# Causal attention in 32-row tiles: each head's score products on its own quarter of TensorE's rows

## The chip, the cores and the metric

The kernel runs on 8 cores of one Trainium2 chip. Each core computes the output rows it owns from the tokens up to them; the cores do not talk to each other. The metric is the time on the device, in microseconds, of the slowest core.

## What is computed

The reference takes 2,048 tokens of 128 channels and applies a feed-forward part with local attention (two layers), then causal attention, then the same feed-forward part again, each with a residual. The change touches the causal attention alone, 16 heads of 8 channels:

```
qkv = x @ W_attn + b_attn
q, k = apply_p_rope(q, positions, D), apply_p_rope(k, positions, D)      # D = 8, H = 16
attn = jnp.einsum('bhqd,bhkd->bhqk', q, k) / scale
attn = jnp.where(causal_mask, attn, jnp.finfo(attn.dtype).min)
y = jnp.einsum('bhqk,bhkd->bhqd', jax.nn.softmax(attn, axis=-1), v)
return y.transpose(0, 2, 1, 3).reshape(B, T, C) @ W_proj + b_proj
```

## The kernel before

The program is three blocks written out by hand, engine by engine, with semaphores: `ffn_block` for all 16 token tiles (128 tokens each), `causal_block`, and `ffn_block` for the 3 tiles that the core owns (`OWN`, 384 queries, `QW`). Each engine runs its list in order. `S[...]` are semaphores; `past` is a wait for a count.

In `causal_block` a head takes a slot of 32 rows (`SLOT`): 8 channels in high and low parts, a row for the negated maximum of its query, and zeros. Four heads (`HG`) make a group of 128 rows, and there are four groups (`NG`). `kT` holds the turned keys of all groups, [128 rows, group, 2048 keys]. A product of one head has to leave out the other three heads of its group. Before, this was done with the queries: `qmT` (for the maxima) and `qT` (for the scores) held each group's turned queries four times, each copy multiplied on ACT by a column of `own`, which is 1 on the rows of one head and 0 elsewhere. The products then ran over all 128 rows.

The work of the block is in two passes over the keys. The **maxima** pass (`max_unit`, L1588, on DVE `unit_max`, L1404) finds the largest score of every query: 192 units, each one head, one own query tile and up to 512 keys; TensorE writes a PSUM bank, and DVE reduces it. The units whose keys reach the own tiles (part 3, 48 of them) are followed by a second product, L1592, that adds the causal mask in the same bank (`K.identb` times `cmask`, bf16, 128x128). The first 48 units (group 0) run ahead of the key steps over six banks, interleaved with the turning of keys (L1537) and with ACT's copies of what was turned: L1455 for keys, L1458 for the four masked copies of the queries. The other 144 units use two banks in turn, so that a unit waits until DVE has reduced the last but one.

The **score** pass has 64 key steps, `KEY_STEPS`: for each group, 16 key tiles. A step has two `score_pair`s of two heads each (L1603, keys as rows of the output, 384 queries as columns; the last three key tiles, `OWN0` on, have fewer columns and a mask product L1606 after each), an exponential on ACT for each pair (L1496, into `pr`), and `weigh` of the step before (L1620, four heads in four column tiles of 32 that run side by side). `lay_out` puts four maxima units in each of steps 0 to 8, three in each of steps 9 to 44 and none after. The list of TensorE in a step is: units, pair 0, units, pair 1, units, `weigh`, units. `qT` of the next group is copied on ACT at key tile 14 by `out_q` (L1486), and for group 0 ahead of the first step.

Of the kernel before, what the change touches and what calls it, by code (L numbers as in the profile page):

```python
# [23 lines left out]
P = 128  # L24
# [30 lines left out]
NG = 4  # L55
# [1155 lines left out]
def causal_block(nc, K, S, dram, after):  # L1211
# [5 lines left out]
    with ExitStack() as stack:  # L1217
# [9 lines left out]
        qmT = sb("qmT", [P, NG, HG, QW], F32R)  # L1227
        qT = sb("qT", [P, 2, HG, QW], F32R)
        own = sb("own", [P, HG])
# [35 lines left out]
        def _(sp):  # L1265
# [7 lines left out]
            sp.dma_start(own[:, :], dram["own"]).then_inc(S["c_in"], 16)  # L1273
# [4 lines left out]
        def _(pool):  # L1278
# [7 lines left out]
            pool.wait_ge(S["c_in"], 16 * 8)  # L1286
# [17 lines left out]
        def _(dve):  # L1304
            ln_vector(dve, nc, K, S, 2)
            ln_apply(dve, nc.vector, K, S, 2)
            dve.wait_ge(S["c_in"], 16 * 8)
# [136 lines left out]
        def _(act):  # L1444
            ln_scalar(act, nc, K, S, 2)

            def out_turned(t):
# [3 lines left out]
                if kind == "y":  # L1451
                    past(act, S["c_qkv"], t - 1)
                    nc.scalar.copy(yT[t % 2], src).then_inc(S["c_turned"], 1)
                elif kind == "k":
                    nc.scalar.copy(kT[:, which, 512 * GO[k]:512 * (GO[k] + 1)], src).then_inc(S["c_turned"], 1)  # L1455
                else:
                    for h in range(HG):
                        copied = nc.scalar.activation(qmT[:, which, h], src[:, 0:QW], ACT.Identity, scale=own[:, h:h + 1])  # L1458
                    copied.then_inc(S["c_turned"], 1)
# [21 lines left out]
            def out_q(n, heads):  # L1481
# [3 lines left out]
                for h in heads:  # L1485
                    nc.scalar.activation(qT[:, n % 2, h], ps[:, MISC, 0:QW], ACT.Identity,  # L1486
                                         scale=own[:, h:h + 1]).then_inc(S["c_q"], 1)
# [17 lines left out]
            out_q(0, range(HG))  # L1505
            for s, (n, kt) in enumerate(KEY_STEPS):
                for pair in range(2):
                    exps(n, kt, pair)
                    if MISC_AT[s] and MISC_AT[s][0] == "q":
                        out_q(MISC_AT[s][1], (2 * pair, 2 * pair + 1))  # L1510
# [4 lines left out]
        def _(pe):  # L1515
# [44 lines left out]
            def misc_free(kind, n):  # L1560

                k = MISC_ORDER.index((kind, n))
                if k:
# [5 lines left out]
                    else:  # L1569
                        pe.wait_ge(S["c_q"], HG * (m + 1))  # L1570
# [9 lines left out]
            def max_unit(unit):  # L1580
# [7 lines left out]
                mm = nc.tensor.matmul(out[:, 0:width], qmT[:, n, h, P * j:P * (j + 1)],  # L1588
                                      kT[:, n, 512 * part:512 * part + width], start=True, stop=not last,
# [6 lines left out]
            def score_pair(n, kt, pair):  # L1596
# [4 lines left out]
                for a in range(2):  # L1601
                    out = ps[:, 2 * (unit % 2) + a, :]
                    mm = nc.tensor.matmul(out[:, off:QW], kT[:, n, P * kt:P * (kt + 1)], qT[:, n % 2, 2 * pair + a, off:],  # L1603
# [60 lines left out]
            for s, (n, kt) in enumerate(KEY_STEPS):  # L1664
# [3 lines left out]
                if kt == 0:  # L1668
                    pe.wait_ge(S["c_q"], HG * (n + 1))
# [46 lines left out]
def constants(core):  # L1716
# [20 lines left out]
    def local_mask(first):  # L1737
# [3 lines left out]
        for i in range(first, NT):  # L1741
# [17 lines left out]
            "own": (r // SLOT == np.arange(HG)[None, :]).astype(f), "rope2_c": by_tile(c2),  # L1759
# [33 lines left out]
```

## Time and profile before

| | |
|---|---|
| median of 3 runs | 880.78 us (880.13 to 881.42) |
| profiled execution: span of the slowest core | 877.2 us |
| the same, all cores | 869.9 to 877.2 us |
| PE busy, share of the span | 687.6 us, 78% |
| PE weight loads (PEld) | 465.4 us, 53% |
| DVE | 649.8 us, 74% |
| ACT | 481.4 us, 55% |
| POOL | 274.1 us, 31% |

The median of the runs lies 3.6 us above the profiled span; what is summed from the trace is summed against the span. Times in the trace are microseconds from the span's start. PE's products are pipelined and the ends of their rows are modelled, so a share of busy time on PE says less than the distance between two starts. PEclk is the clock that was granted to TensorE, as a share of 2.4 GHz; at any moment it is 1.0 (2.4 GHz) or 0.5 (1.2 GHz).

### The profile page before, as it was taken

The page shows a single profiled execution, that of the slowest core. Times are in us where ns is not written, and L with a number is a line of the kernel's source. Part 1 is how long each engine was busy: PE and PEld are TensorE (multiplying, and loading weights), DVE is VectorE, ACT ScalarE, POOL GpSimd, SP SyncE. Part 2 cuts the span into 40 slices and gives each one's busy share as a digit, 9 for nine tenths or more (in the row PEclk, how much of TensorE's full clock was granted, in tenths as well). Part 3 has the DMA queues.
Part 4 walks back from the last instruction along what each step waited for, and adds up shares of the span by engine and source line. Part 5 has one row for each costly group of instructions (what it writes and reads, how often), then busy time and mean ns, then how long its engine had stood idle before and what let it go on. Part 6 is the DMA issues. An engine that isn't in the chain of part 4 may idle for free. (4 is left out here: it accounts for less than half of the span.)

```text
span 877.2 us, 15009 instructions; the slowest of 8 cores (869.9 to 877.2 us)
## 1 busy us (share of the span) xinstructions
PE 687.6 (78%) x5301; PEld 465.4 (53%) x5301; DVE 649.8 (74%) x1656; ACT 481.4 (55%) x1189; POOL 274.1 (31%) x161
## 2 busy tenths in 40 slices
PE   3787767678999778777879567599999996567675
PEld 1335656567564357666765365355555543354363
DVE  2599999996558999999866779777778503942943
ACT  1547666567437376566574225455665682463452
POOL 0482767762002647767420221000000001330330
PEclk9798798979999888878799877989999996786777
DMA  7103121211000021211110130000000000211100
GB/s 211 44 1 87 50 74 50 73 50 50 13 20 5 0 74 50 72 51 50 55 44 1 22 120 1 0 1 1 1 2 1 1 1 1 81 34 34 49 25 10
DMA packets 27019, 33.06 MB, mean 38 GB/s; under 512 B 8424, under 2 KB 15808, under 8 KB 26688
## 3 DMA queue, kind: packets, MB, share of 16 engines
q1 hardware_dynamic: 26944, 32.09, 12.9%
q8 instruction: 43, 0.70, 0.3%
q14 instruction: 32, 0.26, 0.1%
HBM read 11.96 MB, written 0.20 MB: 14 GB/s over the span
## 5 line engine op out<-in xcount | busy, mean ns | idle before, releaser
L822 ACT ACTIVATE sS<-sS,mx 128x128 f32<-128x128 f32 x304 | 118.2, 392 | 75.9 <-DVE mx L583 75.7
L1404 DVE TENSOR_REDUCE c_mparts<-c_ps 128x1 f32<-128x512 f32 (+2 forms) x192 | 118.7, 654 | 35.9 <-PE c_ps L1588 20.1
L1496 ACT ACTIVATE c_pr<-c_ps 128x768 f32<-128x768 f32 (+2 forms) x128 | 93.4, 771 | 55.9 <-PE c_ps L1603 47.9
L335 POOL TENSOR_TENSOR sS<-sS,rinv 128x512 f32<-128x512 f32 x38 | 58.6, 1542 | 135.5 <-DVE rinv L590 135.5
L327 POOL TENSOR_TENSOR qk<-qk,ss 128x1024 f32<-128x1024 f32 x32 | 72.0, 2249 | 73.8 <-DVE ss L534 73.8
L922 PE MATMUL ps<-wqkv,sS 128*128 128x512 f32 x152 | 82.3, 674 | 15.7 <-ACT pt L761 7.9
L513 DVE TENSOR_TENSOR qk<-ta,tb 128x1024 f32<-128x1024 f32 x36 | 91.6, 2543 | 2.9 <-issue 0.3
L987 PE MATMUL ps<-ident,sS 128*128 128x128 f32 x304 | 61.9, 353 | 38.3 <-DVE sS L335 29.1
L440 POOL TENSOR_TENSOR ta<-qk,rc 128x1024 f32<-128x1024 f32 x32 | 83.3, 2603 | 17.9 <-DVE qk L513 15.5
L1588 PE MATMUL c_ps<-c_kT,c_qmT 128*128 128x512 f32 (+2 forms) x192 | 82.4, 459 | 5.3 <-DVE c_vv L1321 3.1
L501 DVE TENSOR_TENSOR tb<-qk,rs 128x512 f32<-128x512 f32 x60 | 85.0, 1455 | 0.0
L583 DVE CUSTOM_DVE_ANT_0 sS<-ps,mask 128x128 f32<-128x128 f32 x304 | 69.2, 284 | 12.4 <-PE ps L975 12.4
L1603 PE MATMUL c_ps<-c_qT,c_kT 128*128 128x384 f32 (+2 forms) x256 | 70.4, 361 | 2.6 <-ACT c_qT L1486 1.7
L941 PE MATMUL ps<-ident,qk 128*128 128x128 f32 x152 | 30.8, 337 | 52.9 <-DVE qk L513 43.1
L987 PEld LDWEIGHTS ps<-ident,sS 128*128 128x128 f32 x304 | 43.0, 177 | 54.4 <-DVE sS L335 36.4
L971 PE MATMUL ps<-qkt 64*64 64x128 f32 x608 | 63.8, 285 | 7.4 <-ACT qkt L769 4.3
L975 PE MATMUL ps<-qkt 64*64 64x128 f32 x608 | 63.8, 285 | 0.0
L971 PEld LDWEIGHTS ps<-qkt 64*64 64x64 f32 x608 | 54.5, 139 | 15.5 <-issue 10.5
L393 POOL MEMSET v<- 128x512 f32 x2 | 1.0, 524 | 195.8 <-POOLq L1217 195.5
L1588 PEld LDWEIGHTS c_ps<-c_kT,c_qmT 128*128 128x128 f32 x192 | 37.4, 198 | 44.0 <-DVE c_mparts L1404 36.8
L922 PEld LDWEIGHTS ps<-wqkv,sS 128*128 128x128 f32 x152 | 31.0, 214 | 54.7 <-issue 51.0
L822 ACT ACTIVATION_READ_ACCUMULATOR sS<-sS,mx 128x1 f32 x304 | 57.3, 188 | 0.0
(180 smaller groups left out, 1514.5 us busy)
## 6 DMA issues: line engine op xcount, KB each, us to landing
vs<-v SPq DMA_DIRECT2D x38, 256.0 KB, 2.4
ve<-v SPq DMA_DIRECT2D x76, 128.0 KB, 2.4
wqkv<-in_wqkv SPq DMA_DIRECT2D x4, 768.0 KB, 5.2
w<-in_w SPq DMA_DIRECT2D x4, 341.0 KB
x_tok<-in_x SPq DMA_DIRECT2D x4, 256.0 KB, 8.2
ta<-in_local_mask SPq DMA_DIRECT2D x1, 1024.0 KB, 9.9
rs<-in_rope_s SPq DMA_DIRECT2D x1, 1024.0 KB, 11.6
wo<-in_wo SPq DMA_DIRECT2D x4, 256.0 KB, 5.1
```

The costliest lines, as they stand in the source:

```text
L327: engine.tensor_tensor(qk[:, i].rearrange("p (h d) -> p h d", d=DH), src.rearrange("p (h d) -> p h d", d=DH), ss[:, i].rearrange("p (h o) ...
L440: nc.gpsimd.tensor_tensor(qk_view(ta[:, p]), qk_view(qk[:, i]), rc[:, i].rearrange("p z (o d) -> p z o d", o=1).broadcast_to((P, 2, 16, DH ...
L501: nc.vector.tensor_tensor(tb[:, z * INNER:(z + 1) * INNER].rearrange("p (h a d) -> p h a d", a=2, d=DH // 2)[:, :, ::-1, :], half, sines(i ...
L513: nc.vector.tensor_tensor(qk2[:, i % 2], ta[:, i % 2], tb[:, :], ALU.add).then_inc(S["rot"], 1)
L822: nc.scalar.activation(prob[:, p, s, :], prob[:, p, s, :], ACT.Exp, scale=-1.0, bias=mx[:, p, s:s + 1], accum_out=rsum[:, p, s:s + 1]).the ...
L922: mm = nc.tensor.matmul(ps[:, qk_bank(i) + z, :], yT[:, P * i:P * (i + 1)], wqkv[:, INNER * z:INNER * (z + 1)], start=True, stop=True)
L971: nc.tensor.matmul(out[0:64, :].rearrange("p (w t) -> p w t", w=2), qt[r:r + DH, p, b, 0:64], windows[:, 1:3] if p else windows[:, 0:4:3], ...
L987: mm = nc.tensor.transpose(ps[:, 4 + z, j * P:(j + 1) * P], prob[:, p, 4 * (h % 2) + h // 2, :], K.ident[:, :])
L1404: nc.vector.tensor_reduce(mparts[:, n % 2, HG * j + h, part:part + 1], ps[:, max_bank(unit), 0:width], AX_X, ALU.max).then_inc(S["c_max"], 1)
L1496: nc.scalar.activation(pr[:, step % 2, 2 * pair:2 * pair + 2, off:], ps[:, 2 * (unit % 2):2 * (unit % 2) + 2, off:QW], ACT.Exp, scale=floa ...
L1588: mm = nc.tensor.matmul(out[:, 0:width], qmT[:, n, h, P * j:P * (j + 1)], kT[:, n, 512 * part:512 * part + width], start=True, stop=not la ...
L1603: mm = nc.tensor.matmul(out[:, off:QW], kT[:, n, P * kt:P * (kt + 1)], qT[:, n % 2, 2 * pair + a, off:], start=True, stop=True, skip_group ...
```

## The change

Each head's product uses its own 32 rows of the array: `kT` and the queries are cut to the rows of the head's slot, which makes a product of 32x128 tiles. Since the other heads' rows are no longer read, the queries are copied once, without a mask, and `own` goes. The mask products (L1592 and L1606 before) stay 128x128.

```
-        qmT = sb("qmT", [P, NG, HG, QW], F32R)
-        qT = sb("qT", [P, 2, HG, QW], F32R)
-        own = sb("own", [P, HG])
+        qmT = sb("qmT", [P, NG, QW], F32R)
+        qT = sb("qT", [P, 2, QW], F32R)
...
-                    for h in range(HG):
-                        copied = nc.scalar.activation(qmT[:, which, h], src[:, 0:QW], ACT.Identity, scale=own[:, h:h + 1])
-                    copied.then_inc(S["c_turned"], 1)
+                    nc.scalar.copy(qmT[:, which], src[:, 0:QW]).then_inc(S["c_turned"], 1)
...
-                for h in heads:
-                    nc.scalar.activation(qT[:, n % 2, h], ps[:, MISC, 0:QW], ACT.Identity,
-                                         scale=own[:, h:h + 1]).then_inc(S["c_q"], 1)
+                nc.scalar.copy(qT[:, n % 2], ps[:, MISC, 0:QW]).then_inc(S["c_q"], 1)
...
-                mm = nc.tensor.matmul(out[:, 0:width], qmT[:, n, h, P * j:P * (j + 1)],
-                                      kT[:, n, 512 * part:512 * part + width], start=True, stop=not last,
+                head = slice(SLOT * h, SLOT * (h + 1))
+                mm = nc.tensor.matmul(out[:, 0:width], qmT[head, n, P * j:P * (j + 1)],
+                                      kT[head, n, 512 * part:512 * part + width], start=True, stop=not last,
                                       skip_group_check=True)
                 if last:
                     mm = nc.tensor.matmul(out[:, width - P:width], K.identb[:, :], cmask[:, 0, :],
...
-                    mm = nc.tensor.matmul(out[:, off:QW], kT[:, n, P * kt:P * (kt + 1)], qT[:, n % 2, 2 * pair + a, off:],
+                    head = slice(SLOT * (2 * pair + a), SLOT * (2 * pair + a + 1))
+                    mm = nc.tensor.matmul(out[:, off:QW], kT[head, n, P * kt:P * (kt + 1)], qT[head, n % 2, off:],
                                           start=True, stop=True, skip_group_check=True)
```

The waits for `c_in` count 7 loads instead of 8, those for `c_q` one copy instead of four.

The order of the instructions on ACT changes. Where group 0's queries and the first keys have been turned, at the start of the block, ACT's list before was (`c_ks` and `c_qs` are keys and queries ahead of turning, `c_hi` their high parts):

```order
L1455 CAST c_kT<-c_ps 128x512
L1458 ACTIVATE c_qmT<-c_ps,c_own 128x384 x4
L1467 COPY c_ks<-c_hi 128x64x8 x2
L1455 CAST c_kT<-c_ps 128x512 x3
L1467 COPY c_ks<-c_hi 128x64x8 x2
L1455 CAST c_kT<-c_ps 128x512
```

and is now, with the line numbers of the changed file:

```order
L1453 CAST c_kT<-c_ps 128x512
L1455 CAST c_qmT<-c_ps 128x384
L1463 COPY c_ks<-c_hi 128x64x8 x2
L1453 CAST c_kT<-c_ps 128x512 x3
L1463 COPY c_ks<-c_hi 128x64x8 x2
L1453 CAST c_kT<-c_ps 128x512
```

One copy stands where four scaled ones stood, and nothing moved past another engine's work. At key tile 14 of a group, the list of ACT before had the next group's query copies in two halves, one behind each exponential:

```order
L1496 ACTIVATE c_pr<-c_ps 128x768 x28
L1496 ACTIVATE c_pr<-c_ps 128x2x256
L1486 ACTIVATE c_qT<-c_ps,c_own 128x384 x2
L1496 ACTIVATE c_pr<-c_ps 128x2x256
L1486 ACTIVATE c_qT<-c_ps,c_own 128x384 x2
L1496 ACTIVATE c_pr<-c_ps 128x2x128 x2
```

and now has one copy behind both:

```order
L1490 ACTIVATE c_pr<-c_ps 128x768 x28
L1490 ACTIVATE c_pr<-c_ps 128x2x256 x2
L1481 CAST c_qT<-c_ps 128x384
L1490 ACTIVATE c_pr<-c_ps 128x2x128 x2
L1490 ACTIVATE c_pr<-c_ps 128x768 x28
```

The list of TensorE keeps its order and its number of instructions. At key tile 13 of group 0, the first own key tile, it now reads as follows (L1599 are scores, L1583 maxima, both in 32x128 tiles now; L1602 and L1587 their masks, 128x128; L1616 is weighing, 128x32):

```order
L1599 MATMUL c_ps<-c_qT,c_kT 128x384
L1602 MATMUL c_ps<-c_cmask,identb 128x128
L1599 MATMUL c_ps<-c_qT,c_kT 128x384
L1602 MATMUL c_ps<-c_cmask,identb 128x128
L1583 MATMUL c_ps<-c_kT,c_qmT 128x256
L1587 MATMUL c_ps<-c_cmask,identb 128x128
L1616 MATMUL c_ps<-c_pr,c_vv 32x384 x4
```

Only the shape of the tile differs from one row to the next; before, all but the last of these rows had the same one.

## Rows read from the trace of the kernel before

**Rows 1.** Spans of the cores, and the mean granted clock.

```profile
core 3: 877.2 us, clock 0.867
```

**Rows 2.** Busy time by stretch: start:end, length, PE, PEld, DVE, ACT, POOL, PEclk, DMA share, GB/s.

```profile
80.00:200.00 120.00, 88.66 (x1099) 76.68 (x1096) 117.87 (x311) 77.11 (x284) 80.04 (x37) 0.82 0.22 62
...
540.00:560.00 20.00, 14.34 (x70) 9.13 (x68) 18.29 (x32) 10.80 (x22) 0.00 (x0) 1.00 0.00 1
...
529.70:569.60 39.90, 28.20 (x135) 19.20 (x135) 33.28 (x62) 18.09 (x36) 2.02 (x2) 0.88 0.00 0
569.60:727.60 158.00, 154.79 (x1012) 84.51 (x1012) 95.29 (x168) 100.81 (x142) 0.00 (x0) 0.98 0.00 1
```

**Rows 3.** In order of time, a step with three maxima: start, length, instruction, idle before.

```profile
605.19 0.85 PE L1620 MATMUL c_ps<-c_pr,c_vv 128*32 128x384 f32 x8
...
605.97 0.50 PE L1588 MATMUL c_ps<-c_kT,c_qmT 128*128 128x512 f32 x1
...
606.51 1.97 DVE L1404 TENSOR_REDUCE c_mparts<-c_ps 128x1 f32<-128x512 f32 x3 [0.52 <-PE c_ps L1588]
606.67 0.40 PE L1588 MATMUL c_ps<-c_kT,c_qmT 128*128 128x512 f32 x1
...
607.26 0.49 PE L1588 MATMUL c_ps<-c_kT,c_qmT 128*128 128x512 f32 x1
...
607.68 0.53 PE L1620 MATMUL c_ps<-c_pr,c_vv 128*32 128x384 f32 x4
```

**Rows 4.** In order of time, a step without maxima.

```profile
706.00 1.51 ACT L1496 ACTIVATE c_pr<-c_ps 128x768 f32<-128x768 f32 x2 [0.36 <-PE c_ps L1603]
...
706.25 0.85 PE L1620 MATMUL c_ps<-c_pr,c_vv 128*32 128x384 f32 x8
...
707.69 0.81 ACT L1496 ACTIVATE c_pr<-c_ps 128x768 f32<-128x768 f32 x1 [0.17 <-PE c_ps L1603]
```

**Rows 5.** Waits behind the query copies, and all of L1486 (ns min/median/max, starts).

```profile
553.80 0.69 DVE L1404 TENSOR_REDUCE c_mparts<-c_ps 128x1 f32<-128x512 f32 x1 [1.64 <-PE c_ps L1588]
...
569.58 0.69 PE L1603 MATMUL c_ps<-c_qT,c_kT 128*128 128x384 f32 x1 [1.74 <-ACT c_qT L1486]
...
L1486 ACT ACTIVATE c_qT<-c_ps,c_own x16: 573/583/601, 567.5 to 696.9; 128x384 fp32r<-128x384 f32 x16
```

**Rows 6.** Local attention, 64x64 tiles: second half of the rows from 89.09.

```profile
88.97 0.27 PE L971 MATMUL ps<-qkt 64*64 64x128 f32 x1
...
89.08 0.27 PE L971 MATMUL ps<-qkt 64*64 64x128 f32 x1
...
89.09 0.32 PE L971 MATMUL ps<-qkt 64*64 64x128 f32 x1
```

**Rows 7.** All mask products (ns min/median/max, first and last start).

```profile
L1592 PE MATMUL c_ps<-c_cmask,identb x48: 229/230/330, 530.0 to 660.6; 128*128 128x128 bf16 x48
...
L1606 PE MATMUL c_ps<-c_cmask,identb x48: 229/230/234, 609.0 to 726.0; 128*128 128x128 bf16 x48
```

**Rows 8.** Maxima product and mask on PE, at 2.4 GHz and at 1.2 GHz.

```profile
650.63 0.36 PE L1588 MATMUL c_ps<-c_kT,c_qmT 128*128 128x256 f32 x1
...
650.88 0.42 PE L1603 MATMUL c_ps<-c_qT,c_kT 128*128 128x384 f32 x1
...
530.14 0.56 PE L1588 MATMUL c_ps<-c_kT,c_qmT 128*128 128x256 f32 x1
...
530.59 0.56 PE L1588 MATMUL c_ps<-c_kT,c_qmT 128*128 128x256 f32 x1
```

**Rows 9.** A change of tile shape on PE in the local attention.

```profile
109.99 0.27 PE L975 MATMUL ps<-qkt 64*64 64x128 f32 x1
110.19 0.33 PE L941 MATMUL ps<-ident,qk 128*128 128x128 f32 x1
```

**Rows 10.** Weighing in step 1, the first after the start at 1.2 GHz.

```profile
575.70 1.10 PE L1620 MATMUL c_ps<-c_pr,c_vv 128*32 128x384 f32 x8
576.73 0.44 PE L1588 MATMUL c_ps<-c_kT,c_qmT 128*128 128x384 f32 x1
```

More of the change, by code:

```diff
@@ L1272, in _ @@
             sp.dma_start(r2s[:, :, :, :], dram["rope2_s"]).then_inc(S["c_in"], 16)
-            sp.dma_start(own[:, :], dram["own"]).then_inc(S["c_in"], 16)
             sp.dma_start(kbias[:, :], dram["key_bias"]).then_inc(S["c_in"], 16)
@@ L1285, in _ @@
             nc.gpsimd.memset(vv[:, :, :, D2 + 1:], 0.0).then_inc(S["c_zero"], 1)
-            pool.wait_ge(S["c_in"], 16 * 8)
+            pool.wait_ge(S["c_in"], 16 * 7)
             nc.gpsimd.tensor_copy(ks[:, :, :, MROW + 2],
@@ L1306, in _ @@
             ln_apply(dve, nc.vector, K, S, 2)
-            dve.wait_ge(S["c_in"], 16 * 8)
+            dve.wait_ge(S["c_in"], 16 * 7)
             nc.vector.tensor_copy(cmask[:, :, :], cmf[:, :, :]).then_inc(S["c_bias"], 1)
@@ L1479, in _, with out_q @@
                 out_turned(t)
-            def out_q(n, heads):
+            def out_q(n):
                 past(act, S["c_st"], 2 * KEY_BASE[n - 1] if n else 0)
                 act.wait_ge(S["c_q_tp"], n + 1)
-                for h in heads:
-                    nc.scalar.activation(qT[:, n % 2, h], ps[:, MISC, 0:QW], ACT.Identity,
-                                         scale=own[:, h:h + 1]).then_inc(S["c_q"], 1)
+                nc.scalar.copy(qT[:, n % 2], ps[:, MISC, 0:QW]).then_inc(S["c_q"], 1)
             def exps(n, kt, pair):
@@ L1503, in out_ot @@
                 nc.scalar.copy(oT[:, 0:QW], ps[:, MISC, 0:QW]).then_inc(S["c_ot"], 1)
-            out_q(0, range(HG))
+            out_q(0)
             for s, (n, kt) in enumerate(KEY_STEPS):
@@ L1508, in _ @@
                     exps(n, kt, pair)
-                    if MISC_AT[s] and MISC_AT[s][0] == "q":
-                        out_q(MISC_AT[s][1], (2 * pair, 2 * pair + 1))
+                if MISC_AT[s] and MISC_AT[s][0] == "q":
+                    out_q(MISC_AT[s][1])
             K.bring_table(nc, ACT.Sqrt)
@@ L1569, in misc_free @@
                     else:
-                        pe.wait_ge(S["c_q"], HG * (m + 1))
+                        pe.wait_ge(S["c_q"], m + 1)
             def turn_queries(n):
@@ L1668, in _ @@
                 if kt == 0:
-                    pe.wait_ge(S["c_q"], HG * (n + 1))
+                    pe.wait_ge(S["c_q"], n + 1)
                 score_pair(n, kt, 0)
@@ L1758, in constants @@
             "valid": by_tile(real), "key_bias": by_tile(np.where(real, 0.0, MASKED)),
-            "own": (r // SLOT == np.arange(HG)[None, :]).astype(f), "rope2_c": by_tile(c2),
+            "rope2_c": by_tile(c2),
             "rope2_s": by_tile(np.stack([-s2, s2], 1)), "causal_mask": causal}
```

## Prediction

> **What bounds the kernel now.** I read the spans first, then busy time and granted clock by stretch, then the shapes of TensorE's products, and last the order in time of single steps of the causal block.
>
> The profiled span is 877.2 us [rows 1]; the median of the runs is 880.78 us, 3.6 us more, which I add unchanged at the end. Only the causal block, 529.7 to 727.6 us, is touched. Its 64 key steps fill 569.6 to 727.6 us, at a mean granted clock of 0.98 of 2.4 GHz, and PE counts as busy for 154.8 of these 158 us [rows 2]. That share must not be read as "PE bounds": ends of products are modelled. The order in time of one step [rows 3] shows what closes the loop. Steps repeat every 2.49 us (weighing starts at 605.19 and 607.68). DVE reduces three maxima in 1.97 us and then idles 0.52 us for L1588. The chain is: the first reduction (606.51, about 0.69 us) frees the bank of the maxima product at 607.26; that product (0.42 us until weighing starts, since its tile shape differs); weighing, 0.78 us (605.19 to 605.97); the last maxima product, 0.54 us until DVE starts (605.97 to 606.51). 0.69 + 0.06 + 0.42 + 0.78 + 0.54 = 2.49. Six early steps have four maxima, one reduction more, and the same products and weighing in their chain. **The score products L1603 are not in this chain**, nor is ACT. In the 19 steps without maxima the period is about 1.7 us (exponentials at 706.00 and 707.69), and there PE (weighing at 706.25) and ACT (1.51 of 1.69 us) share the loop [rows 4].
>
> **The change part by part.**
>
> *Copies.* 32 scaled copies on ACT (16 of L1458, 16 of L1486) become 8 plain ones; three of each four go, 0.46 us apart (the first four of L1486 start at 567.5 and release PE at 569.58, the last of them 0.59 us long [rows 5]). Most are hidden under DVE's reductions. Two kinds show: DVE idles 1.64 us at 553.80 behind turned keys that queue after L1458, and PE waits 1.74 us for L1486 before the first scores. 3 x 0.46 = 1.4 us each; with one more such place and the three later query copies, where two scaled copies no longer stand ahead of an exponential, the gain is 3 to 6 us. ACT issues no DMA here; the one load that goes is small and lands long before DVE and POOL wait for that queue.
>
> *Concurrency.* A product's time goes with its columns, which stay. Products in different rows can overlap: in the local attention the 64-row products of L971 follow each other in one half of the rows after 0.11 us, and where the other half begins the next starts 0.01 us later [rows 6]. So two scores of a pair can stream together, 0.17 us less per pair. In the 45 steps with maxima that buys nothing, as the chain shows; in the 13 plain steps without maxima it buys part of 0.35 us, some 2 us in all. The Trainium skill (TensorE: Matmul & The Clock Gate, Part 3) reports 3.07x for four such tiles; by that the scores' streaming would shrink further, but the sum stays, for the same reason.
>
> *Masks.* This is the first price. 48 maxima products and 48 score products are each followed by a mask product L1592 or L1606 [rows 7], which stays 128x128. Today both have one shape and the mask costs almost nothing: product and mask together take 0.25 us at 650.63 [rows 8]. Now each mask stands between two changes of tile shape. What a change costs: L975 in 64x64 tiles starts at 109.99 and L941 in 128x128 tiles at 110.19, 0.20 us, where equal shapes follow after 0.11 [rows 9]: 0.09 us idle. Then the weights' load is no longer under another product, 0.10 us (the maxima product that follows weighing is recorded with 0.50 us, against 0.40 in the middle of a stream; the one at 605.97 is such a row [rows 3]). That makes 0.2 us per change at 2.4 GHz and, at 1.2 GHz, something between that and its double: I take 0.28. 96 masks are 192 changes, 38 to 54 us of PE time. Around weighing the shape changed before too, so nothing is added there. The Trainium skill (TensorEngine Tiling (Array Packing), Key Properties) says that a change of tiling mode, not of tile alone, drains the engine; the trace agrees, with 0.20 against 0.11 us.
>
> *Clock.* This is the larger price, and a reading of the trace, not a row of this operation. From 80 to 200 us PE is busy 88.66 of 120 us (74%), in 64x64 and 128x64 tiles for much of it, and the granted clock is 0.82. From 540 to 560 us PE is busy 14.34 of 20 us (72%), with whole-array products alone, and the clock is 1.00 [rows 2]. So at the same busy share, work in part of the array went with the low level. The change puts 448 products, all maxima and scores, on a quarter of the rows. The step loop also begins at the low level already: at 569.6 us PE has just waited, and a pair of one maxima product and its mask, 0.25 us at 2.4 GHz, takes 0.45 us at 530.14 [rows 8]. Before, whole-array products brought the clock back within the first steps, as the mean of 0.98 over all 158 us shows. I expect it not to come back in the steps, nor to hold for long between 535 and 566 us.
>
> What 1.2 GHz costs in a step with maxima: both products of 512 columns on the chain go from 0.21 to 0.43 us, +0.42; weighing took 1.03 us from 575.70 to 576.73, with the clock rising inside it [rows 10], against 0.78; fully at the low level between that and 1.56, I take 1.38, +0.60; the two changes around it 2 x 0.08 = +0.16. **Sum +1.18 us a step.**
>
> The sum, in us:
> - before the first exponential: 12 masks (24 changes at 0.28 = 6.7, half under DVE), keys turned at the low level, less 3 of the copies: +4 (0 to +8);
> - steps 0 to 2, with 12 masked maxima, partly at the low level before too: +6;
> - 34 plain steps with maxima, x 1.18: +40;
> - 12 steps on the own keys (8 changes each, 27), 24 masked maxima in them and in two neighbours (48 changes, 13), clock on these 14 steps (about 1.0 each, 14): +54;
> - 13 plain steps without maxima: slower weighing against concurrent scores, and the clock may return: +2 (-2 to +8).
>
> 4 + 6 + 40 + 54 + 2 = +106. 877.2 + 106 = 983 in the span, **987 us** for the median. The bounds of the unknown prices: a change of shape at 0.20 or 0.40 moves about 180 uncovered changes by -14 or +22, weighing at 1.03 or 1.56 moves 50 steps by -18 or +9, the first and the last term add -8 or +10. The same case so gives 947 to 1028.
>
> **Rivals.**
>
> *The clock stays at 2.4 GHz.* For it: PE is hardly ever idle in the steps. Against: the 0.82 above. The chain of plain steps is then unchanged, the 12 own-key steps pay 8 x 0.2 us each where little hides it, 19 us, the masked maxima pay under DVE's slack, and copies and tail return 8: +11, 892 us (884 to 905). The Trainium skill (TensorE: Matmul & The Clock Gate, Part 1) describes a clock that answers to how busy the engine has lately been; by that alone this rival would be the forecast, at 892. This rival's chance: 0.10.
>
> *The low level holds in parts only* (the last steps, or stretches between): 905 to 945 us, 0.08.
>
> *The tiles do not overlap* (each product still waits for the one before). Then PE itself bounds at 1.2 GHz: a plain step is 3 x 0.43 + 4 x 0.32 + 1.38 + loads and changes 0.5 = 4.45 us, 0.8 above the 3.67 of the forecast on 34 steps, and about 1.4 on 13: +45, with the rest as above 1028 to 1045 us. The overlap in [rows 6] speaks against it: 0.07.
>
> *Faster.* One mechanism: a change between 32x128 and 128x128 costs nothing, place L1592 and L1606. Then only the copies (-3 to -6) and the tail (-2) remain: 873 us. It decides when a change costs under 0.03 us (192 x 0.03 = 6) and the clock stays. The 0.20 us of [rows 9] speak against: 0.04. That the two offset each other: 0.01.
>
> **How the numbers follow.** The forecast case has 0.70. With its 947 to 1028, the partial case down to 905 and part of the non-overlap case the range is 905 to 1030 us, 0.8. No other case than the last gives a faster kernel; 0.2% (1.8 us) is what a measurement can tell here. Faster 0.04, same 0.01, slower 0.95.
>
> **What would show it.** Granted clock about 0.5 from the first steps to at least 750 us, where rival B has 1.00; plain steps with maxima of about 2.49 + 1.18 = 3.7 us (2.5 if the clock stays); in an own-key step a gap of 0.1 us or more on both sides of each mask; the two scores of a pair starting within 0.02 us; ACT's query copies one for four, and DVE's 1.64 us gone or moved. The forecast is wrong if the clock in the steps is above 0.8, whatever the masks cost.

## The result and the profile after

The changed kernel takes 968.12 us (967.7 to 968.46, 4 runs) against 880.97 us (880.13 to 881.42, 4 runs) for the kernel before: a ratio of 1.0994, 95% interval 1.0978 to 1.1009. It is 87 us slower; the forecast was 106 us more (987 us), in a range of 905 to 1030 us. Below, a time is the median of all runs of a kernel, while a ratio leaves out the runs in a slower state that any kernel falls into now and then, with a lower clock on one die or both (the profiled runs of 64 rows and of scores alone count as such).

The slowest core, and busy time by stretch on it (columns as in [rows 2]):

```profile
core 5: 966.1 us, clock 0.749
```

```profile
540.00:560.00 20.00, 18.38 (x70) 11.24 (x69) 16.84 (x29) 6.59 (x12) 0.00 (x0) 0.65 0.00 1
...
600.00:640.00 40.00, 36.81 (x150) 13.11 (x150) 19.09 (x35) 14.21 (x19) 0.00 (x0) 0.50 0.00 1
...
760.00:789.50 29.50, 28.26 (x133) 10.12 (x127) 6.50 (x15) 12.96 (x19) 0.00 (x0) 0.50 0.00 1
789.50:810.00 20.50, 19.62 (x147) 7.63 (x143) 0.00 (x0) 16.18 (x23) 0.00 (x0) 1.00 0.00 1
```

PEclk, the third number from the end, is what to look at. Between 540 and 560 us PE is *more* busy than before (18.38 against 14.34 us of 20) and its clock is lower, 0.65 against 1.00 [rows 2]. On this core all key steps up to 789.5 us run at 1.2 GHz. On the other cores too it is 0.50 up to 780 us. Only in the steps without maxima does the clock come back, in their first half.

A plain step with three maxima, in order of time, PE and then DVE, answers to [rows 3]:

```profile
731.79 1.51 PE L1616 MATMUL c_ps<-c_pr,c_vv 128*32 128x384 f32 x8
733.23 0.79 PE L1583 MATMUL c_ps<-c_kT,c_qmT 32*128 32x512 f32 x1
733.24 0.69 PE L1599 MATMUL c_ps<-c_qT,c_kT 32*128 32x384 f32 x3
...
734.81 0.79 PE L1583 MATMUL c_ps<-c_kT,c_qmT 32*128 32x512 f32 x1 [0.46 <-DVE c_mparts L1402]
735.53 0.87 PE L1616 MATMUL c_ps<-c_pr,c_vv 128*32 128x384 f32 x4
```

```profile
734.06 1.29 DVE L1402 TENSOR_REDUCE c_mparts<-c_ps 128x1 f32<-128x512 f32 x2 [1.47 <-PE c_ps L1583]
```

It is the chain of before, stretched. Weighing takes 733.23 - 731.79 = 1.44 us (0.78 before), the maxima product behind it 0.83 us until DVE starts (0.54), the reduction 0.69, the release of the bank 0.06, the maxima product ahead of the next weighing 735.53 - 734.81 = 0.72 (0.42): 3.74 us. A maxima product and a score product in other rows start 0.01 us apart. So the overlap that the change makes possible is real, and it does nothing for this chain. (The Trainium skill, TensorEngine Tiling (Array Packing), Key Properties: different tiles can execute in parallel. The trace agrees, with these 0.01 us.)

A stretch of a step on the own keys on PE:

```profile
633.11 0.58 PE L1583 MATMUL c_ps<-c_kT,c_qmT 32*128 32x256 f32 x1
633.62 0.29 PE L1587 MATMUL c_ps<-c_cmask,identb 128*128 128x128 bf16 x1
633.84 0.58 PE L1599 MATMUL c_ps<-c_qT,c_kT 32*128 32x256 f32 x1
```

No engine is waited for here: TensorE alone is the step. From a product to its mask it is 0.51 us, of which 256 columns at 1.2 GHz are 0.21; from the mask to the next product 0.22, of which 128 columns are 0.11. So 0.30 us pass beyond the columns on the way into a mask and 0.11 on the way out of it, 0.41 for both. Not all of that is the change of shape. These are the masks of the kernel before, at 1.2 GHz and at 2.4 GHz, between the products of [rows 8]:

```profile
530.50 0.33 PE L1592 MATMUL c_ps<-c_cmask,identb 128*128 128x128 bf16 x1
...
650.84 0.23 PE L1592 MATMUL c_ps<-c_cmask,identb 128*128 128x128 bf16 x1
```

There nothing changes shape, and still 0.15 us (1.2 GHz) and 0.10 us (2.4 GHz) pass beyond the columns ahead of the mask, and nothing behind it. Product and mask of these widths took 0.25 us together at 2.4 GHz and 0.45 at 1.2 [rows 8], here 0.73. The two changes therefore cost 0.73 - 0.45 = 0.28 us a pair, some 0.14 each.

Ahead of the first exponential, DVE's wait that was 1.64 us [rows 5] did not go. It grew:

```profile
557.34 7.27 DVE L1402 TENSOR_REDUCE c_mparts<-c_ps 128x1 f32<-128x512 f32 x12 [2.35 <-PE c_ps L1583]
```

The copies of the queries are one for four now (L1455 and L1481, 0.48 us each), but TensorE, which turns the keys, has a clock of 0.65 between 540 and 560 us where it had 1.00.

The time by stretch, in us, as the median over the eight cores of the profiled execution, from the starts of the exponentials and of weighing (in brackets the range over the cores where they differ by over 2 us):

| kernel | first maximum to first exponential | steps 0 to 2 | 34 plain steps with maxima | 14 steps on and next to the own keys | 13 steps without maxima |
|---|---|---|---|---|---|
| before | 43.1 (40.8-43.2) | 10.3 (8.9-11.1) | 90.2 | 32.3 | 23.5 |
| after | 43.7 (43.1-45.7) | 14.1 | 134.2 | 68.4 | 23.5 |
| whole rows | 37.7 | 10.6 | 90.2 | 31.5 | 23.5 |
| same rows | 45.6 | 16.3 | 153.0 | 72.6 | 39.9 |
| masks in 32 rows | 40.1 | 9.8 | 133.1 | 39.3 (37.5-39.8) | 22.5 (21.2-23.5) |
| 64 rows | 42.8 (40.8-45.8) | 14.1 | 113.6 (99.4-127.6) | 54.4 (48.2-64.0) | 21.8 (21.8-24.1) |
| masks last | 43.7 (43.1-45.7) | 14.1 | 132.0 | 55.1 | 23.3 |
| scores alone | 39.6 (39.2-41.6) | 14.6 | 102.9 (101.1-148.1) | 44.7 (44.6-61.4) | 24.1 |
| maxima alone | 45.2 (45.0-47.2) | 17.3 | 188.7 (162.2-188.7) | 56.3 | 23.5 |
| changes alone | 44.2 (43.6-46.9) | 16.2 (12.9-16.2) | 92.8 | 48.5 (48.2-57.1) | 23.8 |
| last steps tiled | 41.2 (40.7-43.2) | 10.3 (8.9-11.1) | 90.2 | 32.5 | 23.7 (22.7-24.5) |
| first and last steps tiled | 41.6 (39.2-41.7) | 12.8 | 90.2 | 32.5 | 21.4 |
| copies aside | 37.9 | 9.8 (9.6-11.3) | 90.2 | 32.3 | 23.5 |

Before to after: +0.6, +3.7, +44.0, +36.1 and 0. The rest of the program has 1.9 us more.

### The profile page after: what moved, and what is told of

The parts are those of the page before. It is cut to its first block and busy times, and to the rows that moved or that the text cites. A ratio compares the mean times of both kernels' runs of the same rounds, so it can differ in the third digit from the quotient of the medians.

```text
span 966.1 us, 14982 instructions; the slowest of 8 cores (958.9 to 966.1 us)
## 1 busy us (share of the span) xinstructions
PE 769.2 (80%) x5301; PEld 468.6 (49%) x5301; DVE 651.4 (67%) x1656; ACT 471.1 (49%) x1165; POOL 274.3 (28%) x161
## 5 line engine op out<-in xcount | busy, mean ns | idle before, releaser
L1583 PE MATMUL c_ps<-c_kT,c_qmT 32*128 32x512 f32 (+2 forms) x192 | 106.1, 714 | 18.9 <-DVE c_mparts L1402 14.7
L1583 PEld LDWEIGHTS c_ps<-c_kT,c_qmT 32*128 32x128 f32 x192 | 43.4, 282 | 102.9 <-DVE c_mparts L1402 91.8
L987 PE MATMUL ps<-ident,sS 128*128 128x128 f32 x304 | 61.9, 354 | 37.5 <-DVE sS L335 29.5
L1599 PE MATMUL c_ps<-c_qT,c_kT 32*128 32x384 f32 (+2 forms) x256 | 83.8, 591 | 1.2 <-ACT c_pr L1490 1.2
L1616 PE MATMUL c_ps<-c_pr,c_vv 128*32 128x384 f32 (+2 forms) x512 | 83.9, 747 | 0.0
L971 PE MATMUL ps<-qkt 64*64 64x128 f32 x608 | 65.6, 291 | 7.9 <-ACT qkt L769 4.8
L987 PEld LDWEIGHTS ps<-ident,sS 128*128 128x128 f32 x304 | 43.2, 177 | 54.0 <-DVE sS L335 37.5
L975 PE MATMUL ps<-qkt 64*64 64x128 f32 x608 | 65.6, 291 | 0.0
## 6 DMA issues: line engine op xcount, KB each, us to landing
ta<-in_local_mask SPq DMA_DIRECT2D x1, 1024.0 KB, 10.6
```

The source lines that it names most:

```text
L971: nc.tensor.matmul(out[0:64, :].rearrange("p (w t) -> p w t", w=2), qt[r:r + DH, p, b, 0:64], windows[:, 1:3] if p else windows[:, 0:4:3], ...
L987: mm = nc.tensor.transpose(ps[:, 4 + z, j * P:(j + 1) * P], prob[:, p, 4 * (h % 2) + h // 2, :], K.ident[:, :])
L1583: mm = nc.tensor.matmul(out[:, 0:width], qmT[head, n, P * j:P * (j + 1)], kT[head, n, 512 * part:512 * part + width], start=True, stop=not ...
L1599: mm = nc.tensor.matmul(out[:, off:QW], kT[head, n, P * kt:P * (kt + 1)], qT[head, n % 2, off:], start=True, stop=True, skip_group_check=True)
L1616: mm = nc.tensor.matmul(ps[SLOT * h:SLOT * (h + 1), ACC, off:QW], vv[:, kt, HG * g + h, :], pr[:, step % 2, h, off:], start=(kt == 0), sto ...
```

## Experiments

**Whole rows: is it the tiles at all?**

```
-                head = slice(SLOT * h, SLOT * (h + 1))
+                head = slice(0, P)
...
-                    head = slice(SLOT * (2 * pair + a), SLOT * (2 * pair + a + 1))
+                    head = slice(0, P)
...
-                                     scale=float(D2) ** -0.5).then_inc(S["c_exp"], 1)
+                                     scale=1e-6).then_inc(S["c_exp"], 1)
```

> The changed kernel with its single copies of the queries, its order and its waits, but with every maxima and score product over all 128 rows. It leaves out the separation of the heads (each score is the sum over four heads), and the exponential's scale is 1e-6, so that its sums stay finite; numbers and sizes of all instructions are those of the changed kernel. Theory (the clock falls because the products fill a quarter of the rows; the changes of shape cost time on top): granted clock in the key steps 0.95 or more, plain steps of 2.49 us, and only the gain of the copies is left: 875 to 878 us. Rival 1 (the clock falls for another reason, such as the new order on ScalarE or the waits): clock near 0.5, above 940 us. Rival 2 (the copies were hidden anyway): clock as in the theory, 880 to 882 us.

Measured: 875.96 us (875.24 to 876.65), ratio to before 0.9955 (0.9936 to 0.9974).

```profile
569.60:727.60 158.00, 154.31 (x1013) 83.69 (x1012) 95.69 (x170) 95.61 (x133) 0.00 (x0) 0.98 0.00 1
```

That is the row of before again: clock 0.98, plain steps 90.2 us. Order, waits and copies are those of the changed kernel, so all of the loss comes from cutting the products to 32 rows, be it through the clock or through the changes of shape around the masks. What is left is the copies' gain, 5.4 us ahead of the first exponential. Both rivals fall.

**Same rows: what is the overlap worth?**

```
-                head = slice(SLOT * h, SLOT * (h + 1))
+                head = slice(0, SLOT)
```

(and the same for the scores)

> The changed kernel with every maxima and score product in rows 0 to 31, whatever its head, so that two such products can never stand in different rows. It leaves out heads 1 to 3 of each group (their scores are those of head 0). Theory (products in different rows stream together, and without that TensorE itself bounds the steps at 1.2 GHz): the clock stays at 0.5, a plain step with three maxima goes from 3.73 to 4.2 to 4.5 us, and the total is 1000 to 1030 us. Rival (the score products are beside the chain of the step, so overlap buys nothing at either clock): plain steps stay at 3.73 us, 966 to 972 us.

Measured: 1011.71 us (1006.29 to 1012.36). One step:

```profile
699.58 1.51 PE L1616 MATMUL c_ps<-c_pr,c_vv 128*32 128x384 f32 x8
...
703.87 1.51 PE L1616 MATMUL c_ps<-c_pr,c_vv 128*32 128x384 f32 x8
```

The step is 4.29 us and PE never idles in it, neither here nor in the steps without maxima:

```profile
600.00:640.00 40.00, 40.00 (x134) 20.94 (x134) 20.91 (x35) 13.77 (x17) 0.00 (x0) 0.50 0.00 1
800.00:820.00 20.00, 20.00 (x90) 9.23 (x88) 1.05 (x3) 9.29 (x14) 0.00 (x0) 0.50 0.00 1
```

This also answers a question that the changed kernel leaves open, whether PE's short waits for DVE pull the clock down: without any, it is 0.50 as well. At 1.2 GHz the changed kernel lives on its overlap, which takes TensorE's list off the path and leaves DVE's chain at 3.73 us. In the 34 plain steps, at the same clock, that is worth 153.0 - 134.2 = 18.8 us. In the 13 steps without maxima it is 39.9 against 23.5 us, but there the clock stays at 0.50 in one kernel and comes back to 1.00 in the other, so these 16.4 us are overlap and clock together. With both, the tiles would have cost 131 us, not 87.

**Masks in 32 rows: the changes of shape taken out.**

```
-                    mm = nc.tensor.matmul(out[:, width - P:width], K.identb[:, :], cmask[:, 0, :],
+                    mm = nc.tensor.matmul(out[:, width - P:width], K.identb[head, :], cmask[head, 0, :],
```

(and the same for the score masks)

> The changed kernel with its 96 mask products in the rows of the head that they follow (32x128 tiles too, the same count and columns). It leaves out the mask for all but 32 of the queries or keys of each product. Nothing changes shape around a mask any more; the changes around weighing stay. Theory (clock and changes of shape are two separate prices): the clock stays at 0.5 in the plain steps with maxima, which keep 3.7 us; steps on the own keys fall from about 5.9 to about 4 us; total 925 to 948 us. Rival 1 (the gaps of the changes pulled the clock down): clock back at 1.0 in the steps, 880 to 895 us. Rival 2 (a change of shape costs next to nothing, the 36 us of the own-key steps are clock alone): 960 us or more.

Measured: 926.86 us (926.0 to 930.33), ratio 1.0551 (1.0516 to 1.0585). First the clock, then a step on the own keys:

```profile
600.00:640.00 40.00, 35.87 (x193) 14.42 (x187) 20.12 (x38) 14.43 (x21) 0.00 (x0) 0.50 0.00 1
```

```profile
626.40 1.51 PE L1616 MATMUL c_ps<-c_pr,c_vv 128*32 128x384 f32 x8
...
630.04 1.08 PE L1616 MATMUL c_ps<-c_pr,c_vv 128*32 128x256 f32 x8
```

3.64 us for this step. The same one in the changed kernel is 6.42:

```profile
638.95 0.87 PE L1616 MATMUL c_ps<-c_pr,c_vv 128*32 128x384 f32 x4
...
645.37 1.08 PE L1616 MATMUL c_ps<-c_pr,c_vv 128*32 128x256 f32 x8
```

The clock is still 0.50 and the plain steps keep 133 us, so the two prices are apart: the rows hold the clock down, the changes cost on the own keys. Of the 36.1 us there, 68.4 - 39.3 = 29.1 go with the changes and 7.0 stay (the 29.1 is an upper bound for the changes: in the last of these steps the clock was up again in this kernel, and masks and products of different rows stream side by side in it, which masks of 128 rows prevent). By the rows above, 72 masked pairs at 0.28 us are 20 us; how the rest divides isn't shown.

**64 rows: a dose.**

```
-                head = slice(SLOT * h, SLOT * (h + 1))
+                head = slice(64 * (h % 2), 64 * (h % 2 + 1))
...
-                    head = slice(SLOT * (2 * pair + a), SLOT * (2 * pair + a + 1))
+                    head = slice(64 * a, 64 * (a + 1))
```

> The changed kernel with every maxima and score product over 64 rows (64x128 tiles, the two heads of a pair in different halves). It leaves out the separation of two heads. Masks stay 128x128, so that the number of changes of shape is that of the changed kernel. Theory (it is the filled part of the array that counts): half the rows give more of the clock back than a quarter; granted clock between 0.5 and 1.0 over the steps, total 900 to 962 us, and the plain steps are a mixture of about 2.5 and about 3.7 us. Rival 1 (any tile smaller than the array has the low clock): clock 0.5 throughout, plain steps 3.7 us or a little more, 965 to 980 us. Rival 2 (only the smallest tiles have it): clock 0.95 or more, 885 to 900 us.

Measured: 952.48 us (941.49 to 957.86), ratio 1.0745 (1.0692 to 1.0798). The cores are far apart, 906 to 955 us in the profiled execution and 912 to 940 in the fastest. Two of them between 600 and 700 us, core 0 and core 5:

```profile
600.00:700.00 100.00, 97.15 (x396) 40.33 (x394) 46.59 (x84) 34.84 (x48) 0.00 (x0) 0.53 0.00 1
...
600.00:700.00 100.00, 93.02 (x523) 40.93 (x520) 61.76 (x110) 45.45 (x63) 0.00 (x0) 0.82 0.00 1
```

A plain step on core 2, and one on core 5:

```profile
654.40 1.51 PE L1616 MATMUL c_ps<-c_pr,c_vv 128*32 128x384 f32 x8
...
658.14 1.51 PE L1616 MATMUL c_ps<-c_pr,c_vv 128*32 128x384 f32 x8
```

```profile
660.16 0.85 PE L1616 MATMUL c_ps<-c_pr,c_vv 128*32 128x384 f32 x8
...
662.64 0.85 PE L1616 MATMUL c_ps<-c_pr,c_vv 128*32 128x384 f32 x8
```

3.74 us and 2.48 us for the same instructions. With half the rows the clock goes up and down, at times of its own on each core, and where it is up a tiled plain step costs what it cost before. Both rivals fall: 64 rows neither hold it down throughout nor leave it alone.

**Masks last: fewer changes, the same products.**

```
-                    if kt >= OWN0:
-                        mm = nc.tensor.matmul(out[:, off:off + P], K.identb[:, :], cmask[:, 1, :],
-                                              start=False, stop=True, skip_group_check=True)
+                if kt >= OWN0:
+                    for a in range(2):
+                        mm = nc.tensor.matmul(ps[:, 2 * (unit % 2) + a, off:off + P], K.identb[:, :], cmask[:, 1, :],
+                                              start=False, stop=True, skip_group_check=True)
```

> The changed kernel with another order in the 24 score pairs on the own keys: both scores, then both masks, in place of score, mask, score, mask. The computation is complete. That is two changes of shape fewer for each pair, 48 of 192, and nothing else. Theory (a change of shape at 1.2 GHz costs TensorE about 0.19 us on its path, 9.2 us for the 48 changes of a group as the last runs showed): 9 us less, and up to 4 more where the two scores now stream together: 950 to 960 us, all of it in the steps on the own keys; plain steps stay at 3.73 us. Rival (the mask products themselves cost, or their waits, not the changes): 965 us or more.

Measured: 954.38 us (950.28 to 970.14), ratio 1.0828 (1.0783 to 1.0872), 14 us less than the changed kernel.

```profile
632.65 0.58 PE L1599 MATMUL c_ps<-c_qT,c_kT 32*128 32x256 f32 x2
633.16 0.39 PE L1603 MATMUL c_ps<-c_cmask,identb 128*128 128x128 bf16 x2
633.49 0.58 PE L1583 MATMUL c_ps<-c_kT,c_qmT 32*128 32x256 f32 x1
```

A masked pair takes 633.49 - 632.65 = 0.84 us where it took 635.29 - 633.84 = 1.45. That is 0.41 less for one way into a mask and one way out of it, and 0.2 for two scores that now stream together. The steps on the own keys give 13.3 us back, as expected.

**One half of the change, then the other.** For the scores alone, `qmT` and the maxima products are those of before; for the maxima alone, `qT` and the score products are:

```
+                mm = nc.tensor.matmul(out[:, 0:width], qmT[:, n, h, P * j:P * (j + 1)],
+                                      kT[:, n, 512 * part:512 * part + width], ...      # scores alone
...
+                    mm = nc.tensor.matmul(out[:, off:QW], kT[:, n, P * kt:P * (kt + 1)],
+                                          qT[:, n % 2, 2 * pair + a, off:], ...          # maxima alone
```

> One half of the change: the score products (and the queries for them, copied once) as in the changed kernel, the maxima products over 128 rows with four masked copies of the queries, as before. The computation is complete. In a plain step TensorE's shape now changes six times in place of two. Theory: the four more changes cost 0.6 to 0.8 us of TensorE's time in a step with maxima, against some 0.5 us that it has to spare, and the array is fuller than in the changed kernel, so that the clock may hold at 2.4 GHz on some cores and not on others: 905 us where it holds, up to 1000 us where it does not; the half of the change is then not half of its price. Rival (each half costs its share of the products, and the two add up to 87 us): 915 to 930 us on every core, with plain steps between 2.5 and 3.7 us.

> The other half: the maxima products (and one copy of the queries for them) as in the changed kernel, the score products over 128 rows with masked copies, as before. The computation is complete. Six changes of shape in a plain step here too, and the scores no longer stream side by side. Theory: low clock in the steps, and TensorE itself sets a plain step of 4.2 to 4.8 us: 990 to 1040 us, more than both halves together. If the clock holds instead, 905 to 920 us. Rival (the two halves add up to 87 us): 915 to 950 us on every core.

Measured: scores alone 910.55 us (907.03 to 971.09), ratio 1.0317 (1.0281 to 1.0353), maxima alone 1016.72 us (1009.31 to 1023.69), ratio 1.1534 (1.1467 to 1.16). The halves are +30 and +136 us, the whole +87: they don't add up, and each rival falls. With the scores alone, in the profiled execution, seven cores end at 902 to 908 us and core 5 at 969; in the other three executions no core ended later than 909.4 us. Core 0, then core 5, between 600 and 700 us:

```profile
600.00:700.00 100.00, 99.67 (x561) 43.37 (x561) 68.70 (x117) 52.12 (x69) 0.00 (x0) 1.00 0.00 1
```

```profile
600.00:700.00 100.00, 100.00 (x329) 37.66 (x329) 42.18 (x70) 31.55 (x41) 0.00 (x0) 0.50 0.00 1
```

One program, PE busy all the time on both, and one core at 2.4 GHz while the other stays at 1.2: 561 of its products are recorded where the other has 329. (The Trainium skill, TensorE: Matmul & The Clock Gate, Part 1, lets the clock follow how busy the engine has recently been. By busy time these cores would be alike; the trace has 1.00 and 0.50.) Both cores begin the steps at 0.50; core 0 rises between 580 and 590 us, core 5 not before 743. That is one core in one execution. But with the maxima alone, too, core 1 has a clock of 1.00 between 762 and 782 us and core 3 0.50, both in plain steps and with PE busy for 20.00 of the 20 us. Why one core stays low where another rises isn't shown. The plain step on core 0 is 2.81 us (655.44 to 658.25), 0.32 more than before for four more changes of shape, at 0.22 us each less TensorE's slack. With the maxima alone a step is 5.48 us, more than the 4.2 to 4.8 expected:

```profile
719.96 1.51 PE L1619 MATMUL c_ps<-c_pr,c_vv 128*32 128x384 f32 x8
721.40 0.79 PE L1587 MATMUL c_ps<-c_kT,c_qmT 32*128 32x512 f32 x1
722.12 1.01 PE L1602 MATMUL c_ps<-c_qT,c_kT 128*128 128x384 f32 x2
723.06 0.79 PE L1587 MATMUL c_ps<-c_kT,c_qmT 32*128 32x512 f32 x1
```

1.44 + 3 x 0.72 + 2 x 0.94 = 5.48: whole-array scores between tiled maxima have nothing to overlap with, and every change is paid at 1.2 GHz.

**The changes alone.** The kernel before, with one edit:

```
-                    mm = nc.tensor.matmul(out[:, width - P:width], K.identb[:, :], cmask[:, 0, :],
+                    mm = nc.tensor.matmul(out[:, width - P:width], K.identb[0:SLOT, :], cmask[0:SLOT, 0, :],
```

(and the same for the score masks)

> The kernel before, all maxima and score products over 128 rows with masked copies, and only its 96 mask products in 32x128 tiles (rows 0 to 31). It leaves out the mask for all but 32 of the queries or keys of each product. The 192 changes of shape of the changed kernel are there, the quarter of the rows is not (for the short masks alone). Theory (the changes are a price of their own, about 0.2 us each at 2.4 GHz too, less what TensorE has to spare): about 7 us in each of the first three groups' steps on the own keys (12 such steps and their 24 masked maxima; 48 changes a group at 0.2 us is 9.6, less 0.5 us of slack in each of four steps), 4 in the last group, little ahead of the steps; 900 to 910 us, plain steps unchanged at 2.49 us and a clock of 1.0 there. Rival 1 (the changes cost only together with the low clock): 881 to 886 us. Rival 2 (the changes also pull the clock down): above 920 us.

Measured: 918.15 us (913.7 to 957.08), ratio 1.0396 (1.0354 to 1.0437): 37 us, above the 900 to 910 expected. Three stretches of core 4 tell why, plain steps, steps on the own keys, plain steps again:

```profile
600.00:612.00 12.00, 11.81 (x73) 6.16 (x72) 9.70 (x15) 7.00 (x10) 0.00 (x0) 1.00 0.01 1
```

```profile
625.00:640.00 15.00, 15.00 (x68) 8.43 (x71) 7.36 (x14) 4.90 (x8) 0.00 (x0) 0.66 0.01 1
640.00:660.00 20.00, 20.00 (x124) 11.02 (x128) 16.18 (x26) 12.16 (x17) 0.00 (x0) 1.00 0.00 1
```

So where the changed masks stand close together the clock is down, with PE busy all the time, and in the plain steps of whole-array products it is back. Rival 1 falls. Rival 2 has the mechanism in part and the size wrong. In part, because the masks also fill only 32 rows here: no run separates the changes of shape from these 96 short products. The changes themselves, at 2.4 GHz:

```profile
615.03 0.44 PE L1603 MATMUL c_ps<-c_qT,c_kT 128*128 128x384 f32 x1
615.40 0.23 PE L1606 MATMUL c_ps<-c_cmask,identb 32*128 32x128 bf16 x1
615.55 0.39 PE L1588 MATMUL c_ps<-c_kT,c_qmT 128*128 128x256 f32 x1
615.87 0.22 PE L1592 MATMUL c_ps<-c_cmask,identb 32*128 32x128 bf16 x1
616.03 0.44 PE L1603 MATMUL c_ps<-c_qT,c_kT 128*128 128x384 f32 x1
```

0.37 us for 384 columns (0.16) and 0.15 for 128 (0.05): 0.21 beyond the columns into the mask, 0.10 out of it. With one shape throughout it was 0.10 and nothing. A pair of 256 columns and a mask takes 0.48 us (615.55 to 616.03) where it took 0.25 [rows 8], so the two changes cost 0.23 us. For 96 pairs that is 22 us (27 at the 0.28 of 1.2 GHz). So by estimate 10 us or more of the 37 are the clock.

**Tiles where the clock may hold.** The kernel before, with tiled scores in the 13 last plain steps, from a fifth, unmasked copy `qU`:

```
+                    head = slice(SLOT * (2 * pair + a), SLOT * (2 * pair + a + 1))
+                    plain = n == NG - 1 and kt < OWN0
+                    mm = nc.tensor.matmul(out[:, off:QW], kT[head if plain else slice(0, P), n, P * kt:P * (kt + 1)],
+                                          qU[head, :] if plain else qT[:, n % 2, 2 * pair + a, off:],
```

> The kernel before, with 32x128 tiles in one place: the score products of the last group's first 13 key tiles (13 steps without maxima) read one more, unmasked copy of the queries. All else, masks and own keys too, is as before, with masked copies over 128 rows. The computation is complete. Theory (two scores that stream side by side shorten a step only where TensorE has no maxima products and the clock stays up): the 13 steps fall from 23.5 us to 21 us, nothing else changes, 878 to 879 us, a ratio of 0.997. Rival 1 (the quarter of the rows pulls the clock down here as well): 885 to 895 us. Rival 2 (ScalarE sets these steps): 881 us.

> As the last one, and the first two key steps of the first group in 32x128 tiles as well, so that TensorE waits for one unmasked copy before the first score; the four masked copies follow on ScalarE, one behind each of the first four exponentials. The computation is complete. Theory: the wait of 1.74 us for the copies falls by 1.2 to 1.5 us, and 0.3 to 0.8 of it is lost again to changes of shape between whole-array maxima and tiled scores in these two steps: 877 to 878.5 us. Rival (the copies behind the exponentials, 0.58 us each, delay the second and third step by as much): no gain over the last one, or 1 us more.

Measured: 880.34 us, ratio 1.0008 (0.9995 to 1.0022), and with the first two steps as well 881.4 us, ratio 1.0017 (0.9997 to 1.0036). Neither gains. The first ends at the 881 us of its rival 2, but not by that rival's mechanism, since the second kernel's steps are shorter. In the first the clock between 692 and 715 us was 0.78 to 0.93 on the eight cores, core 1 and core 5 here, where before it is 1.00:

```profile
692.00:715.00 23.00, 21.17 (x151) 7.59 (x143) 1.05 (x3) 18.38 (x29) 0.00 (x0) 0.78 0.01 1
...
692.00:715.00 23.00, 21.72 (x168) 7.38 (x167) 1.05 (x3) 19.83 (x29) 0.00 (x0) 0.93 0.00 1
```

The steps take 22.7 to 24.5 us, against 23.5. In the second kernel the clock there was 1.00 on six cores and 0.93 on two, and they take 21.4, the 2 us that the theory had. So in the first it is in part the clock of rival 1; why it held better in the second isn't shown. In the second kernel the first exponential starts 1.79 us after the first copy in place of 3.31, and steps 0 to 2 take 2.4 us more, so it was the rival of the second run that came true.

**Copies aside.** What the change did bring, the copies, can be had without tiles:

```
 TURNS = ([("y", k, 0) for k in range(4)] + [turn for k in range(4) for turn in
-          [("k", k, 0), ("qm", 0, k)] + [("k", k, g) for g in range(1, NG)]])
+          [("k", k, 0)] + [("qm", 0, k)] * (k < 2) + [("k", k, g) for g in range(1, NG)]]
+         + [("qm", 0, 2), ("qm", 0, 3)])
...
+            K.bring_table(nc, ACT.Exp)
             out_q(0, range(HG))
...
+                    pe.wait_ge(S["c_q"], HG * (n + 1) if n else 2)      # pair 0; pair 1 waits for all four
```

> The kernel before, tiles and masked copies as they were, with the copies moved out of the way: the queries of groups 2 and 3 for the maxima are turned and copied behind the last maxima of group 0, not between the turned keys; TensorE starts the first score pair when two of the four copies for the scores are there, and the second pair with all four; ScalarE's table for the exponential is loaded ahead of these copies. The computation is complete. Theory (the first run of this study showed 5.5 us of the copies on the path ahead of the first exponential): the two waits of VectorE for turned keys, 1.64 and 0.78 us, go, and the first exponential starts 1 to 1.3 us earlier behind its copies: 3 to 3.7 us less, 877 us, a ratio of 0.996, all of it ahead of the first exponential. Rival (VectorE's maxima fill the time anyway and the late copies hold up the turned queries of the scores): 880 to 882 us.

Measured: 875.73 us against 878.82, ratio 0.9971 (0.9953 to 0.9989): 0.3% faster than the kernel before, with an interval just clear of 1. DVE and ACT ahead of the first exponential (L1498):

```profile
544.67 19.81 DVE L1406 TENSOR_REDUCE c_mparts<-c_ps 128x1 f32<-128x512 f32 x33
```

```profile
561.80 3.88 ACT L1460 ACTIVATE c_qmT<-c_ps,c_own 128x384 fp32r<-128x384 f32 x8 [1.55 <-PE c_ps L1540]
565.71 1.28 ACT L132 ACT_TABLE_LOAD   x1
567.11 1.98 ACT L1488 ACTIVATE c_qT<-c_ps,c_own 128x384 fp32r<-128x384 f32 x4
569.24 0.81 ACT L1498 ACTIVATE c_pr<-c_ps 128x768 f32<-128x768 f32 x1 [0.16 <-PE c_ps L1606]
```

33 reductions in a row, where before they stood in three lots with 1.64 and 0.78 us between. The stretch falls from 43.1 to 37.9 us. Its whole is more than the 3.7 us expected (TensorE's clock is up sooner on some cores before too: 40.8 there); the time says 3.1. Three things were moved at once, and no run says what each is worth.

## Why the prediction was right, and where not

- **The clock** was the larger price, as forecast: 1.2 GHz in all steps up to 789.5 us, with PE as busy as before ahead of the first exponential, and busy for 92% of the steps (36.81 of 40 us). Whole rows (875.96 us), half of them (2.48 or 3.74 us a step) and a quarter (3.73 us throughout) show that the rows are the cause. Masks in 32 rows, with few changes of shape, and same rows, with PE never idle, leave the clock at 0.50, so neither the changes around the masks nor PE's waits are needed for it. The rival "the clock stays" falls, and so does its base, busy time: PE was busy for 40.00 of 40 us at 0.50 with same rows.
- **Plain steps:** +44.0 us for 34 of them, forecast 40. By the chain, weighing cost 0.66 more (forecast 0.60), the two products with the changes around them 0.59 (0.58).
- **The steps on the own keys** failed in size, and this is most of the error: +36.1 us, forecast +54. The term that was mis-sized is the price of a change of shape, 0.28 us, put on top of what product and mask took before. Measured the same way, it is 0.73 - 0.45 = 0.28 us for a pair of changes, where the forecast has 0.56: half. At 2.4 GHz too it is 0.23 us for a pair, where the forecast's 0.09 us of idle time and 0.10 us for the weights make 0.4. By the rows the changes in these steps are then 20 us if nothing hides them, and by masks in 32 rows 29 at most, in place of 27 + 13 = 40. For the clock, 14 in the forecast, the one count leaves 16 us and the other 7.
- **Before the first exponential and steps 0 to 2:** +0.6 and +3.7, forecast +4 and +6. The copies' gain was 5.4 us with whole rows, inside the 3 to 6; in the changed kernel, with the clock down for part of this stretch, it is gone again (DVE waits 2.35 us where it waited 1.64).
- **Steps without maxima:** 0, forecast +2. The clock came back within them, and tiled pairs at 2.4 GHz then ran at 1.60 us a step, against 1.8 before. That the slow start and the fast end come to 0 is chance.
- **No overlap** would have meant 1012 us, where the rival said 1028 to 1045; the 0.01 us between starts in other rows speak against it.
- "What would show it" had no word for the masks between other shapes pulling the clock down by themselves, as they do in the kernel with the changes alone (by the changes or by their 32 rows). In the changed kernel nothing of it can be seen, since the clock is down already.
- **The total** is nearer than its worst term, in part by luck: 18 us too much on the own keys and 8 on the other stretches stand against 4 too little in the plain steps and 1.9 elsewhere.

What stays open: how the 37 us of the changes alone divide between the clock and the changes beyond the estimate above, whether it was the changes or the short masks that took the clock down there, and why the same steps run at one level on one core and at the other on the next.

## What to carry to other kernels

Before cutting a product to fewer rows of the array, ask what else TensorE does in that stretch: here, with all maxima and scores in 32 rows, it ran at 1.2 GHz while it counted as busy, and everything that shared the stretch slowed down with it (the weighing, whose shape hadn't changed, from 0.78 to 1.44 us a step). Look at the granted clock, not only at the busy share. Put products of one tile shape together; a lone product of another shape cost 0.23 us at 2.4 GHz and 0.28 at 1.2 in its two changes. And ask whether the cheap part of an idea can be had alone: here the copies' order gave 0.3% where the tiles cost 10%.

## What the runs showed of the hardware that was not expected

- The same program on cores of one chip at different levels: with scores alone 1.00 and 0.50 for 100 us, with PE busy 99.67 and 100.00 of them (one core, one execution), and with maxima alone 1.00 and 0.50 for 20 us, PE busy 20.00 on both.
- A visit to another tile shape costs nearly the same at both levels, 0.23 us at 2.4 GHz and 0.28 at 1.2, and the same whether a 32x128 product visits 128x128 tiles or the other way round: beyond the columns 0.21 and 0.10 us into and out of the mask at 2.4 GHz, 0.30 and 0.11 at 1.2, of which 0.10 and 0.15 us ahead of the mask were there without a change.
- ACT's table for the exponential takes 1.28 us to load, and the first exponential starts right behind it in both kernels (570.84 and 573.57 us). Most of the load stands beside the first score products. With the load moved ahead of the copies, the exponential starts 0.23 us after TensorE's next product, where it started 0.46 us after it before and 0.69 us in the changed kernel.
- Behind the key steps, where TensorE is hardly busy, the changed kernel's trace has a third granted clock beside 1.00 and 0.50: 0.81 between 835 and 840 us on core 5.
